# Gate logits of the expert routing computed three iterations behind, inside the cross-attention stage

### Which function is being tuned?

```python
def _layernorm(x, axis=-1, eps=1e-05):
    m = jnp.mean(x, axis=axis, keepdims=True)
    v = jnp.var(x, axis=axis, keepdims=True)
    return (x - m) / jnp.sqrt(v + eps)

def _routed_moe(x, gate_w, w0, w1, wo):
    T = x.shape[0]
    logits = jnp.einsum('td,de->te', x, gate_w)
    top_logits, top_idx = jax.lax.top_k(logits, K)
    top_w = jax.nn.softmax(top_logits, axis=-1)
    cw = jnp.zeros((T, E), dtype=x.dtype).at[jnp.arange(T)[:, None], top_idx].add(top_w)
    out = jnp.zeros_like(x)
    for e in range(E):
        h = jax.nn.silu(x @ w0[e]) * (x @ w1[e])
        out = out + cw[:, e:e + 1] * (h @ wo[e])
    return out
...
    x = x + _L1_xattn_ref(_layernorm(x, axis=-1), ctx_2048, L1_xattn_wq, L1_xattn_bq, L1_xattn_wkv, L1_xattn_bkv, L1_xattn_wp, L1_xattn_bp)
    x = x + _L1_ffn_ref(_layernorm(x, axis=-1), L1_ffn_gate_w, L1_ffn_w0, L1_ffn_w1, L1_ffn_wo, L1_ffn_decoder_segment_ids, L1_ffn_decoder_positions)
```

### Which lines change?

The loop over eight batches in the routing stage goes. Iteration i of the cross stage now also does batch i-3: VectorE takes the row statistics at the end of iteration i-1, GpSimd refines the reciprocal deviation, ScalarE normalises both tiles, TensorE turns them and multiplies them with the gate weights, VectorE copies the logits out. One iteration is added at the end. VectorE's statistics of the cross stage's own layer norm move from the middle of iteration i to the end of iteration i-1. In the routing stage ScalarE normalises all 16 tiles once more, for the rows that are scattered. The third keys are projected ahead of the third queries.

```diff
-    A = (("x", 0), ("scale", 0), ("turn", 1), ("proj", 1), ("k", 1), ("k", 2), ("q", 3), ("turn", 0), ("proj", 0))
+    A = (("x", 0), ("scale", 0), ("turn", 1), ("proj", 1), ("k", 1), ("r", 0), ("k", 2), ("r", 1), ("q", 3), ("turn", 0),
+         ("proj", 0))
...
-        for i in range(-1, NB + 2):
+        for i in range(-1, NB + 3):
             step(i, i % 2)
...
+            def turn_rows(i, t):
+                pe.wait_ge(r["xn_ready"], (i - 3) * TT + (t + 1))
+                done(i, "r", t, pe_turn(pe, fill(i, "r", t), cxn[:, t, :], ident))
+
+            def route_logits(i, t):
+                taken(i, "r", t)
+                if t == 0 and i > 3:
+                    pe.wait_ge(r["logits_ready"], i - 3)
+                c = 8 * (DH0 + 1) + t * NE
+                for k in range(KT_D):
+                    last = pe.matmul(ps[:, 7, c:c + NE], cOs[:, k * P:(k + 1) * P], Wg[:, k, :], start=(k == 0),
+                                     stop=(k == KT_D - 1))
+                last.then_inc(r["first_logits"] if t == 0 else r["logits_full"], 1)
...
                     if ahead and u % 2 == 0:
                         queries(i, u // 2)
+                    if routed and u == 4:
+                        turn_rows(i, 0)
                     if ahead and u % 2 == 1:
                         keys(i, u // 2)
...
                 if behind:
                     values(i, before, 6)
+                if routed:
+                    route_logits(i, 0)
+                    turn_rows(i, 1)
                 if ahead:
+                    keys(i, 3)
                     queries(i, 3)
-                    keys(i, 3)
+                if routed:
+                    route_logits(i, 1)
                 if behind:
                     values(i, before, 7)
                     turn_out(i, 0)
...
+            def rows_turned(i, t):
+                o = full(i, "r", t)
+                if t == 0:
+                    act.wait_ge(st.x_done, min(2 * (i - 1), NT))
+                else:
+                    act.wait_ge(r["first_logits"], i - 2)
+                taken("r", t, act.copy(cOs, o))
+
+            def route_rows(i):
+                act.wait_ge(r["rstd_ready"], i - 2)
+                for t in range(TT):
+                    n = TT * (i - 3) + t
+                    act.activation(cxn[:, t, :], X[:, n, :], ACT.Identity, bias=rbias[:, n:n + 1], scale=rrstd[:, n:n + 1]
+                                   ).then_inc(r["xn_ready"], 1)
...
-                    for j in (1, 2):
-                        query_high(i, j)
-                        key_high(i, j)
+                    query_high(i, 1)
+                    key_high(i, 1)
+                if routed:
+                    route_rows(i)
+                if ahead:
+                    query_high(i, 2)
+                if routed:
+                    rows_turned(i, 0)
+                if ahead:
+                    key_high(i, 2)
                 if now:
                     act.copy(TOPH[0:NH0, :], full(i, "top", 0)[0:NH0, 0:T]).then_inc(st.top_high, 1)
+                if routed:
+                    rows_turned(i, 1)
...
-                    if after and u == 1:
-                        ln_stats(dve, ch, st, i + 2)
...
                 if behind:
+                    dve.wait_ge(st.pv_full, i * 4)
+                if routed:
+                    take_logits(i - 3)
+                if behind:
                     normalise(i, 1, 1)
...
                 if ahead:
                     context_values(i, par, 1)
+                if i <= NB - 4:
+                    ln_stats(dve, ch, st, i + 3)
+                if st.has(i, "stats"):
+                    route_stats(i - 2)
                 if behind:
                     quantise_out(i, 1)
...
         def dve_route(dve, ch):
-            def make(b):
...
-            ln_stats(dve, ch, r_norm, 0)
-            dve.wait_ge(r["rstd_ready"], 1)
-            make(0)
...
             dve.wait_ge(r["logits_ready"], NB)
...
         def act_route(act):
-            def batch(b, nxt):
...
-            over_batches(act, batch)
+            act.wait_ge(r["logits_ready"], NB)
+            for n in range(NT):
+                last = act.activation(XN[:, n, 0:D], X[:, n, :], ACT.Identity, bias=rbias[:, n:n + 1], scale=rrstd[:, n:n + 1])
+            last.then_inc(r["kept"], 1)
             act.wait_ge(r["gate_in"], 1)
             act.activation(gate_tmp[:, 1, :], gate_tmp[:, 0, :], ACT.Exp).then_inc(r["gate_exp"], 1)
```

More of the change, by code:

```diff
@@ L317, in has @@
         first, last = {("turn", 0): (1, NB), ("proj", 0): (1, NB), ("turn", 1): (2, NB + 1), ("proj", 1): (2, NB + 1),
-                       ("values", 0): (1, NB), ("top", 0): (0, NB - 1), ("probs", 0): (0, NB - 1),
+                       ("r", 0): (3, NB + 2), ("r", 1): (3, NB + 2), ("stats", 0): (2, NB + 1), ("values", 0): (1, NB), ("top", 0): (0, NB - 1), ("probs", 0): (0, NB - 1),
                        ("probs", 1): (1, NB)}.get((kind, n), (-1, NB - 2))
@@ L465, in decoder @@
         cOn, cOs = [rowb[:, 4, :], cst[:, C_MUL:C_MUL + D]], rowb[:, 5, :]
+        keep = sb("route_keep", [P, NT * NE + 4 * NT + TT + TT + KT_D * NE])
+        logits = keep[:, 0:NT * NE].rearrange("p (n e) -> p n e", e=NE)
+        rmv = keep[:, NT * NE:NT * NE + 2 * NT].rearrange("p (n s) -> p n s", s=2)
+        rrstd = keep[:, NT * NE + 2 * NT:NT * NE + 3 * NT]
+        rveps = keep[:, NT * NE + 3 * NT:NT * NE + 3 * NT + TT]
+        rnewton = keep[:, NT * NE + 3 * NT + TT:NT * NE + 3 * NT + 2 * TT]
+        rbias = keep[:, NT * NE + 3 * NT + 2 * TT:NT * NE + 4 * NT + 2 * TT]
+        Wg = keep[:, NT * NE + 4 * NT + 2 * TT:].rearrange("p (k e) -> p k e", e=NE)
         stats = small[:, 0:12].rearrange("p (t s) -> p t s", t=TT)
@@ L495, in decoder @@
         blockinv = small[:, 184:200]
+        r = {n: sem(f"route_{n}") for n in (
+            "stats_ready", "rstd_ready", "xn_ready", "first_logits", "logits_full", "kept", "logits_ready",
+            "mask_ready", "counts_full", "plan_ready", "gate_in", "gate_exp", "scattered", "gate_w")}
         causal = Attention("causal", sem, causal=True, items={
@@ L1512, in context_values @@
                 done(i, "v", n, pe_project(pe, o, lambda k: CT[:, k, n * P:(n + 1) * P], lambda k: Wkv[:, k, D:2 * D]))
+            def turn_rows(i, t):
[10 more added lines that the diff above has]
+                last.then_inc(r["first_logits"] if t == 0 else r["logits_full"], 1)
             def step(i, par):
                 now, ahead, behind, late = st.has(i, "top"), st.has(i, "q"), st.has(i, "values"), st.has(i, "probs", 1)
+                routed = st.has(i, "r")
                 before = 1 - par
@@ L1575, in pe_cross @@
             pe.wait_ge(st.ones_ready, 1)
+            pe.wait_ge(r["gate_w"], 16)
             st.over(pe, step)
@@ L1624, in out_turned @@
                 taken("turn", t, act.copy(OTb, blocks(full(i, "turn", t))))
+            def rows_turned(i, t):
[11 more added lines that the diff above has]
+                                   ).then_inc(r["xn_ready"], 1)
             def step(i, par):
-                now, ahead, late = st.has(i, "top"), st.has(i, "q"), st.has(i, "probs", 1)
+                now, ahead, late, routed = st.has(i, "top"), st.has(i, "q"), st.has(i, "probs", 1), st.has(i, "r")
                 if late:
@@ L1753, in context_values, with route_stats, take_logits @@
                                                 rowb[:, BV, :].rearrange("p (h d) -> p h d", h=NH0), ALU.add))
+            def route_stats(b):
+                for t in range(TT):
+                    last = dve.bn_stats(stats[:, t, :], X[:, TT * b + t, :])
+                ch.done(last)
+                for t in range(TT):
+                    last = dve.bn_aggr(rmv[:, TT * b + t, :], stats[:, t, :])
+                ch.done(last)
+                if b > 0:
+                    dve.wait_ge(r["rstd_ready"], b)
+                ch.done(dve.tensor_scalar(rveps, rmv[:, TT * b:TT * (b + 1), 1], LN_EPS, None, ALU.add))
+                dve.tensor_scalar(rrstd[:, TT * b:TT * (b + 1)].bitcast(I32), rveps.bitcast(I32), -0.5, 1597463007.0, ALU.mult,
+                                  ALU.add).then_inc(r["stats_ready"], 1)
+            def take_logits(b):
+                dve.wait_ge(r["logits_full"], b + 1)
+                c = 8 * (DH0 + 1)
+                dve.tensor_copy(logits[:, TT * b:TT * (b + 1), :],
+                                ps[:, 7, c:c + TT * NE].rearrange("p (t e) -> p t e", t=TT)).then_inc(r["logits_ready"], 1)
             def step(i, par):
-                now, ahead, behind = st.has(i, "top"), st.has(i, "q"), st.has(i, "values")
+                now, ahead, behind, routed = st.has(i, "top"), st.has(i, "q"), st.has(i, "values"), st.has(i, "r")
                 after = i <= NB - 3
@@ L1806, in dve_cross @@
             quantise_x(0)
+            ln_stats(dve, ch, st, 1)
             st.over(dve, step)
@@ L1817, in add_bias, with route_newton @@
```

(36 more changed lines are left out.)

### What did one profiled run look like?

How to read it: one execution, slowest core, us unless ns; L and a number is a source line. 1 busy time by engine, 2 the same in 40 slices (tenths; PEclk the granted TensorE clock), 3 DMA queues, 4 the chain that set the end, 5 groups by cost and what they waited for, 6 DMA issues and landing times.

```text
span 2512.1 us, 35151 instructions
## 1 busy us (share of the span) xinstructions
PE 2161.2 (86%) x11128; PEld 1689.2 (67%) x11128; DVE 1822.9 (73%) x2984; ACT 1212.1 (48%) x2230; POOL 674.7 (27%) x876
## 2 busy tenths in 40 slices
PE   4998988883578999999579999975399999999997
PEld 3666665552336878888448878864388888888885
DVE  4688888888763666666446766534399999999996
ACT  2454544441433334433224333211388888888884
POOL 1022211212432101000121211013335555555453
PEclk9999999985688999999889999755699999999998
DMA  5000000000600000000063333134313331333110
GB/s 215 1 1 9 8 8 8 8 9 9 265 0 13 13 12 15 15 12 16 12 110 81 85 82 83 29 133 179 113 43 130 144 137 54 126 144 121 62 42 8
DMA packets 85461, 160.60 MB, mean 64 GB/s; under 512 B 39482, under 2 KB 64314, under 8 KB 81152
## 3 DMA queue, kind: packets, MB, share of 16 engines
q1 hardware_dynamic: 68448, 113.75, 14.5%
q0 software_dynamic: 11312, 35.55, 4.0%
q10 hardware_dynamic: 5616, 10.23, 1.4%
HBM read 98.51 MB, written 33.18 MB: 52 GB/s over the span
## 4 chain that ended last, share of the span: by engine, by line
PE 64%; DVE 20%; issue 6%; POOL 4%; ACT 3%; DMA 1%; SPq 1%; DVEq 0%; ACTq 0%; POOLq 0%; PEldq 0%
PE ps L673 18%; PE ps L2378 8%; PE ps L2380 8%; PE ps L2379 8%; PE ps L1130 4%; PE ps L1449 3%; DVE scr L890 2%; PE ps L1152 2%; DVE small L523 2%; PE ps L1461 1%; DVE small L1685 1%; PE ps L2373 1%; POOL sorted_rows L2238 1%; PE ps L1141 1%; DVE small L896 1%
## 5 line engine op out<-in xcount | busy, mean ns | idle before, releaser
L2492 DVE TENSOR_TENSOR ring<-W,ring 128x1024 fp32r<-128x1024 f32 x390 | 468.8, 1251 | 30.3 <-ACT ring_last L2452 19.7
L2452 ACT CAST ring<-W 128x1024 fp32r x390 | 397.4, 1052 | 123.2 <-PE ps L2380 114.4
L673 PE MATMUL ps<-scr,W 128*128 128x256 f32 (+1 forms) x1408 | 339.6, 386 | 13.1 <-DVEq L1747 4.3
L673 PEld LDWEIGHTS ps<-scr,W 128*128 128x128 f32 (+1 forms) x1408 | 253.0, 189 | 62.6 <-issue 9.3
L673 PE MATMUL ps<-W,scr 128*128 128x512 f32 x512 | 247.0, 627 | 18.0 <-DVE scr L954 10.0
L2378 PE MATMUL ps<-ring,rows_turned 128*128 128x512 f32 x546 | 216.5, 397 | 6.4 <-DVE ring L2492 6.4
L536 POOL TENSOR_TENSOR small<-small 128x2 f32<-128x2 f32 x144 | 35.3, 245 | 669.5 <-DVE small L529 662.0
L2380 PE MATMUL ps<-ring,rows_turned 128*128 128x512 f32 x546 | 213.9, 392 | 0.0
L2379 PE MATMUL ps<-ring,rows_turned 128*128 128x512 f32 x546 | 213.8, 391 | 0.0
L837 ACT ACTIVATE scr<-scr,small 128x128 f32<-128x128 f32 (+1 forms) x256 | 113.3, 443 | 188.2 <-DVE small L896 188.1
L2536 POOL TENSOR_SCALAR scr<-scr,cst 128x512 f32<-128x512 f32 x38 | 138.6, 3648 | 196.7 <-ACT scr L2435 191.3
(11 more groups left out here) (291 smaller groups left out, 4699.7 us busy)
## 6 DMA issues: line engine op xcount, KB each, us to landing
W<-in_w SPq DMA_DIRECT2D x16, 2048.0 KB, 12.0
W<-in_wo SPq DMA_DIRECT2D x8, 2048.0 KB, 17.1
sorted_rows<-scr POOLq DMA_DIRECT2D x1, 10062.0 KB, 44.7
rowb<-sorted_rows ACTq DMA_DIRECT2D x39, 256.0 KB, 2.7
query_rows<-q_high SPq DMA_DIRECT2D x64, 128.0 KB, 3.0
key_rows<-k_high SPq DMA_DIRECT2D x64, 128.0 KB, 3.2
W<-in_w_qkv SPq DMA_DIRECT2D x2, 3072.0 KB, 12.4
W<-in_ctx_t SPq DMA_DIRECT2D x8, 512.0 KB, 3.7
```

The lines of the kernel that those rows point to most:

```text
L673: last = pe.matmul(o, w(k), x(k), start=(k == 0), stop=(k == KT_D - 1))
L2452: act.copy(ring[slot][:, 0, :], chunk_of_weights(off[c >= UPS], c)).then_inc(ex["chunk_high"], 1)
L2492: dve.tensor_tensor(ring[slot][:, 1, :], chunk_of_weights(off[c >= UPS], c), ring[slot][:, 0, :].bitcast(F32), ALU.subtract).then_inc(ex[" ...
```

### How long did it take before?

| what | value |
|---|---|
| time, median of 3 runs (lowest to highest) | 2515.2 us (2511.77 to 2515.85) |
| the profiled execution: its time, its span | 2513.97 us, 2512.1 us |
| granted TensorE clock, mean over the span | 0.913 of full speed |
| busy over the span: TensorE, weight loads | 2161.2 us (86%), 1689.2 us (67%) |
| busy over the span: VectorE, ScalarE, GpSimd | 1822.9 us (73%), 1212.1 us (48%), 674.7 us (27%) |

### What did the forecast say?

The prediction took the routing loop to be bound by latency, a 58.5 us chain hopping between engines. Its terms, -36 + 5 + 6 + 7 + 10 = -8 us, gave 2507 us, with a range of 2493 to 2521.

### Faster or slower?

Run time stayed within half a per cent, up by 0.39%.

The changed kernel takes 2524.07 us (median of 13 runs, 2514.54 to 2526.63) against 2512.42 us of the kernel before (13 runs, 2508.58 to 2517.73). The ratio is 1.0039, with a 95% interval of 1.0027 to 1.005: slower by about 10 us by this ratio, by 11.7 us by the medians, where a gain of 8 us had been forecast (2507 us). The profiled execution has a span of 2524.8 us, 12.7 us more than before.

A forecast was written before the change was run, and what follows sets the result against it.

The forecast's parts named there:

- what the shorter routing is worth: Routing stage: of the 58.5 us latency chain only 22 us stay, so the stage is 36 us shorter.
- ScalarE's second normalisation: Routing stage: normalising 16 tiles again takes 9.4 us, about 4 hidden under the search for the best experts; 5 us charged.
- iterations 7 and 8: Cross stage iterations with little slack: TensorE's added routing work, 5.9 us per batch, charged with 6 and 7 us.
- the full iterations: Four cross stage iterations: VectorE carries much of the chain; 2.5 us each, 10 in all, for turn, bank and delayed rounding.
- The way to the other side: Full iterations: statistics ahead of rounding and bank rotation stall each by 6 us, not 2.5; 2521 us; slower chance 0.23.
- A stall by the bank: Full iterations: second keys wait for a rotated PSUM bank; part of the 2.5 us charge, or of the 6 us stall.

### Why was the prediction wrong?

**The main cause.** The changed kernel is slower because VectorE takes row statistics, 1.9 us for a set, at the end of an iteration ahead of the rounding of the second output tile. TensorE works in program order, and early in the next iteration it turns that rounded tile. At the end of iterations 2, 3 and 4 there are two sets, the cross stage's own and the routing's: TensorE waits 2.4 us, and while it waits the granted clock falls to 1.2 GHz, for some 10 us. At the end of iteration 6 the routing's set alone makes it wait 1.9 us. With the same instructions, but the rounding ahead of the statistics, the kernel took 2493.74 us instead of 2524.07: the order alone costs 30.3 us (medians of two sets of rounds, in which the kernel before took 2512.42 and 2512.67), and without it the change would have made the kernel faster by 0.7% (ratio 0.9932). In the profiled executions the borders, each from the residual late in one iteration to the residual early in the next, became shorter by 18.4 us behind iterations 2, 3 and 4, and by 11.7 us behind iterations 6, 7 and 8.

**Right: what the shorter routing is worth.** The forecast counted 22 us left from the end of the cross stage (8 for the logits of batch 6, 6 for the statistics of batch 7, 8 for its turns and logits) and 36 us gained. Measured are 22.4 us from the last residual to the first use of all logits, against 60.4 before, so 38.1 us gained; the three parts took 8.3, 5.8 and 8.3 us.

**Slightly too small: ScalarE's second normalisation.** Charged with 5 us, it cost 7.2 us (18.2 against 11.0 us from the first search for the best experts to the first scatter). The forecast took the 0.59 us of a copy for each of 16 tiles; an activation with scale and bias from columns took 0.80 us, and 16 in a row 11.38 us, 0.71 each. The Trainium skill, "ScalarE: Activation LUTs", section "What ACT_TABLE_LOAD costs", gives 186 ns plus 0.833 ns per element, some 93 ns for each scale or bias that comes from a column, and an overlap of some 93 ns back to back. An estimate by this page is 0.80 us for one and 0.71 us in a row; the trace agrees.

**Near in size, by luck: iterations 7 and 8.** Charged with 6 and 7 us for TensorE's routing work at 1.2 GHz, they became 7.9 and 7.8 us longer (from the early residual of one iteration to that of the next: 41.7 to 49.6 us, and 31.0 to 38.8). But with the rounding ahead of the statistics, and all of TensorE's work as it was, they took 45.9 and 32.3 us, 5.5 us above the kernel before for both together. The larger part of the 15.7 us is the order again, which the forecast had not charged here.

**The step that failed: the full iterations.** The forecast charged 2.5 us each, 10 us for the four in which TensorE has routing work beside a full load (iterations 3 to 6), for a first turn, a PSUM bank and the rounding that statistics delay. From the early residual of iteration 2 to that of iteration 7 the stage took 252.8 us instead of 222.0, so 30.8 us more. Of these, 24.4 lie in the borders behind iterations 2 to 6. The mechanism was named, the rounding delayed by statistics, but its size was off for three reasons. Iteration 2 was left out, though it takes both statistics. The delay was summed as if it were a cost in proportion: behind iterations 2 to 4 one set fits into the slack (the kernel before with its own statistics moved alone took 2509.19 us, and its border 15.40 instead of 14.71 us), and two go past it; behind iteration 6, where TensorE has less other work, one set is too much (15.73 instead of 11.17 us). And the wait was priced without what follows it. A border behind iterations 2 to 4 with both sets takes 21.6 us, with a single set 15.4. Of these 6.2 us the longer wait is 1.9 (2.4 against 0.5), and 4.1 are the same four groups of TensorE work behind it, 8.63 us at the lower clock against 4.52 at the higher. The other 6.4 of the 30.8 us lie between the borders, nearly all in iterations 3 and 6, where the mean clock was 0.90 while TensorE was busy without a gap; what made it fall there stays open.

**The way to the other side.** The forecast named it: a stall of 6 us in each full iteration rather than 2.5, by the statistics ahead of the rounding and by the rotation of the PSUM bank, with 2521 us. The borders grew by 5.3, 6.9 and 7.0 us behind iterations 2 to 4, and the time was 2524.07. That statistics delay the rounding is shown by the order alone. A stall by the bank was not seen: from the early to the late residual of iteration 5 TensorE is busy for all of the 29.52 us, and that stretch is only 0.2 us longer than before.

**The clock as an amplifier.** In the three borders a wait of 2.4 us goes with a mean clock of 0.76 over 21.6 us, and more was lost behind the wait (4.1 us) than by its growth (1.9 us). The Trainium skill, "TensorE: Matmul & The Clock Gate", section "A second HAM failure mode: psum-queue depth-cycling", tells of a kernel in which frequent short idle times between groups of multiplications made the clock swing between its two levels, and throughput was lost to the falls and returns. The trace agrees on the loss behind an idle time; but here a single wait of 2.4 us in each border, and not frequent short ones, goes with the fall. What the wait and the clock would each cost alone was not tried by itself; the split comes from the rows.

**TensorE's routing work.** The rival cause, that this work fills TensorE and lowers its clock, isn't the main one: with the cross stage's own statistics put back into the middle of an iteration, and all routing work left where it is, the kernel took 2509.9 us. (That is 16.2 us above the 2493.74 us with both sets behind the rounding: the routing's set still stood ahead of it, and an iteration was 1 us longer in its middle.) It isn't free either. One pass per iteration filled TensorE's idle time; with the logits of iterations 3 to 6 multiplied twice the kernel took 2538.63 us, 14.6 more, where 0 to 4 had been expected.

### What carries over to other kernels?

When work is added to an engine that has room, put it behind whatever another engine waits for, and not just into the iteration: the same two sets of statistics cost 30.3 us ahead of the rounding that they had nothing to do with. Slack on such a chain is a threshold, so add up everything that is put ahead of one hand-over before pricing any of it, and do so for the last iterations too, where less work covers the hand-over: there one set was too much. And price a new wait of TensorE with the work behind it, which may run at the lower clock.

### What did the runs show of the hardware that was not expected?

A single wait of 2.4 us between two iterations (TensorE busy for 18.76 of 21.62 us there) was followed by about 9 us of work at 1.2 GHz; a wait of 0.5 us in the same place was followed by none.

The clock also fell where TensorE never stood idle in the profile. The first half of iteration 3 (from its early to its late residual) shows it busy for 32.92 of 32.92 us at 0.90, that of iteration 5, with the same instructions, for 29.52 of 29.52 us at 1.00, and with the logits multiplied twice it was 36.30 of 36.30 us at 0.86. In these stretches the busy time of TensorE doesn't tell whether the clock holds; why it fell there stays open.
